# A third hop of a graph kernel that stores its sums per entry, and a fused stage that gathers them beside the node rows

**Trace summary.** The page is one execution under the profiler, slowest core; times in us unless marked ns, Lnnn a source line. Parts: engine busy times, 40 slices in busy tenths (PEclk is TensorE's granted clock), DMA queues, the critical chain, the costliest instruction groups (busy, mean ns, idle before and its releaser), DMA issues. The chain is left out here.

```text
span 5450.1 us, 69662 instructions
## 1 busy us (share of the span) xinstructions
PE 2734.6 (50%) x12793; PEld 1769.3 (32%) x12793; DVE 3633.0 (67%) x13264; ACT 2186.8 (40%) x4741; POOL 3182.4 (58%) x3077
## 2 busy tenths in 40 slices
PE   0000000077788687555554888888833377771111
PEld 0000000044455454333332444444422255551111
DVE  6767655466788787555554888888857677763333
ACT  0000000055566566333333666666645466651111
POOL 5676526655555454777775443433246577767776
PEclk9855555599999999777776999999955599995555
DMA  4565131022466788666663444443435555552222
GB/s 72 104 125 106 9 9 3 14 72 75 119 168 167 139 161 150 126 120 122 116 123 79 114 109 107 115 109 107 96 92 158 134 166 168 167 153 77 83 86 71
DMA packets 865338, 584.89 MB, mean 107 GB/s; under 512 B 191758, under 2 KB 776045, under 8 KB 865224
## 3 DMA queue, kind: packets, MB, share of 16 engines
q1 hardware_dynamic: 545578, 390.64, 24.9%
q0 software_dynamic: 118400, 140.40, 15.8%
q10 hardware_dynamic: 201296, 53.20, 6.3%
HBM read 377.65 MB, written 264.73 MB: 118 GB/s over the span
## 5 line engine op out<-in xcount | busy, mean ns | idle before, releaser
L1555 POOL DMA_INDIRECT b_rows<-node_ext,b_stage x400 | 407.3, 1018 | 583.2 <-POOLq L78 459.3
L1221 POOL DMA_INDIRECT h_rows<-e_rows,h_stage x400 | 407.0, 1017 | 249.0 <-POOLq L78 112.9
L344 PE MATMUL ps_dh<-dxT,w1s 128*128 128x512 f32 x784 | 445.7, 697 | 88.0 <-PEq L78 87.9
L353 PE MATMUL ps_do<-w2s,dh 128*128 128x128 f32 x3136 | 406.2, 283 | 0.0
L1237 POOL DMA_INDIRECT node_ext<-h_outr,h_stage_add x200 | 319.0, 1595 | 132.7 <-POOLq L78 80.8
L353 PEld LDWEIGHTS ps_do<-w2s,dh 128*128 128x128 f32 x3136 | 368.8, 193 | 48.0 <-issue 48.0
L331 ACT ACTIVATE dh<-ps_dh,b1s 128x512 f32<-128x512 f32 x392 | 267.8, 686 | 194.3 <-ACTq L78 193.9
L320 ACT ACTIVATE dn<-dx,db,dr 128x128 f32<-128x128 f32 x784 | 322.4, 481 | 22.9 <-ACTq L78 22.4
L1471 POOL DMA_INDIRECT m_got<-layer_rows,m_stage x200 | 199.6, 998 | 204.7 <-DVE m_stage L1458 118.8
L545 POOL DMA_INDIRECT rec_src<-rb_moved,rb_stage x200 | 198.6, 993 | 193.4 <-POOLq L78 135.6
L1221 POOL DMA_INDIRECT h_rows<-node_ext,h_stage x200 | 200.0, 1000 | 158.9 <-POOLq L78 94.7
(11 more groups left out here) (404 smaller groups left out, 9010.4 us busy)
## 6 DMA issues: line engine op xcount, KB each, us to landing
dx<-in_x SPq DMA_DIRECT2D x196, 256.0 KB
out<-dy SPq DMA_DIRECT2D x196, 256.0 KB, 2.1
node_ext<-in_x ACTq DMA_DIRECT2D x50, 1000.0 KB, 8.5
e_rows<-h_outr SPq DMA_DIRECT2D x100, 256.0 KB
h_keep<-keep_src SPq DMA_DIRECT2D x150, 128.0 KB
h_e1r<-e_rows SPq DMA_DIRECT2D x50, 256.0 KB, 4.4
h_e2r<-e_rows SPq DMA_DIRECT2D x50, 256.0 KB, 5.5
layer_rows<-b_normal SPq DMA_DIRECT2D x50, 256.0 KB
```

Source lines behind the costliest of these rows:

```text
L344: nc.tensor.matmul(ps_dh[c][:], w1s[:, c * D:(c + 1) * D], dxT[s][:], start=True, stop=True)\
L353: last = nc.tensor.matmul(ps_do[:, j * P:(j + 1) * P], dh[s][:, c, j * P:(j + 1) * P], w2s[:, c, :], start=False, stop=(j == TG - 1 and c ...
L1221: gp.indirect_dma_start(rows[s][:, j, :], None, table, bass.IndirectOffsetOnAxis(ap=stage[s][:, j:j + 1], axis=0), bounds_check=bound, oob ...
L1555: gp.indirect_dma_start(rows[par][:, k, j, :], None, node_ext[0:N], bass.IndirectOffsetOnAxis(ap=stage[par][:, k, j:j + 1], axis=0), bound ...
```

**Starting point.**

| | us |
|---|---|
| median of 3 runs | 5404.38 |
| profiled execution, its own time | 5451.77 |
| its span | 5450.1 |
| VectorE busy | 3633.0 (67%) |
| GpSimd busy | 3182.4 (58%) |
| TensorE busy | 2734.6 (50%) |
| ScalarE busy | 2186.8 (40%) |

**Task.**

```python
# layer 0: three hops; an edge carries weight * row of dst into src's node
emb = acc = x
for _ in range(3):
    emb = segment_sum(edge_weight[:, None] * emb[dst], src, N)
    acc = acc + emb
x = layernorm(x + acc / 4)
# layer 1: typed attention over the edges (W_kqv and W_a by node type, rel_att by edge type)
x = layernorm(x + relu(attention(x[src], x[dst], edge_type, by dst)))
# layer 2: 0.5 * x + 0.5 * mean over the edges of x[src], by dst
x = layernorm(x + 0.5 * x + 0.5 * mean_by_dst(x[src]))
# layer 3: two graph convolutions 128 -> 256 -> 128 with self loops
x = layernorm(x + gcn(relu(gcn(x, W1, b1)), W2, b2))
```

**Patch.** The third hop's result goes, by plain stores, to a table `acc_rows` with one row per entry and a row of zeros at the end. `node_ext` stays as loaded and has no spare rows; its fact 2 is now the entry's number counted from 0, with NONE (the row of zeros) as the default, so the hops use it as an index without further arithmetic. In the fused stage GpSimd gathers a group's node rows one step earlier, VectorE copies fact 2 of the landed rows into a list, GpSimd gathers the rows of `acc_rows` by that list, and VectorE adds both before the moments. The preparation drops the index of the scatter.

```diff
-        node_ext = dram("node_ext", (N + EP, XW))
+        node_ext = dram("node_ext", (N, XW))
...
+        acc_rows = dram("acc_rows", (EP + 1, D))
...
-                    nc.gpsimd.memset(tab[:], 0.0)
+                    for k, v in ((0, 0.0), (2, float(NONE)), (3, 0.0)):
+                        nc.gpsimd.memset(tab[:, :, k], v)
...
-                    nc.gpsimd.iota(pos_k[:], pattern=[[HALF * P, 2], [1, P]], base=N, channel_multiplier=P)
-                    nc.gpsimd.iota(entry_k[:], pattern=[[P, NT]], base=1, channel_multiplier=1).then_inc(g_iota, 1)
+                    nc.gpsimd.iota(entry_k[:], pattern=[[P, NT]], base=0, channel_multiplier=1).then_inc(g_iota, 1)
...
-                            bound_add = gp.to_reg(N + EP - 1)
+                        with gp.Fori(0, BODIES) as i:
                             for s in range(2):
-                                nc.gpsimd.memset(outr[s][:], 0.0).then_inc(cleared, 1)
-
-                            def both(i, o, s, nxt, more):
-                                if more:
-                                    gather(s)
-                                gp.wait_ge(copied, 2 * i + (3 + s))
-                                take(gp, add_staged)
-                                for j in range(TG):
-                                    gp.indirect_dma_start(
-                                        node_ext, bass.IndirectOffsetOnAxis(ap=stage_add[s][:, j:j + 1], axis=0),
-                                        outr[s][:, j, :], None, bounds_check=bound_add, compute_op=ALU.add)\
-                                        .then_inc(stored[s], 16)
-
-                            def first(_):
-                                for s in range(2):
-                                    gather(s)
-
-                            skewed(gp, (0, 1), first, both, peel=2)
-                            for s in range(2):
-                                gp.wait_ge(stored[s], 64 * BODIES)
-                        else:
-                            with gp.Fori(0, BODIES) as i:
-                                for s in range(2):
-                                    gather(s)
+                                gather(s)
...
+                        out_rows = e1_rows if first_hop else acc_rows if last_hop else e2_rows
+                        for s in range(2):
+                            sp.nop().then_inc(stored[s], 16)
...
+                            sp.wait_ge(copied, 2 * i + (3 + s))
+                            sp.dma_start(rows_of(out_rows, i, s), outr[s][:]).then_inc(stored[s], 16)
...
-                                V.tensor_copy(k_got[:, bass.ds(tile, TG)], rows[s][:, :, D + 2])
+                                V.tensor_copy(k_pick[:, bass.ds(tile, TG)], rows[s][:, :, D + 2])
...
-                                if not isinstance(i, int) or i:
-                                    dve.wait_ge(stored[s], 64 * i)
-                                V.tensor_copy(stage_add[s][:], k_add[:, bass.ds(i * (2 * TG) + s * TG, TG)])\
-                                    .then_inc(add_staged, 1)
-
-                        skewed(dve, (0, 1), lambda s: front(0, s), both, ch, peel=2, head=1 if last_hop else 0)
-                        if first_hop:
-                            none = scaled[0][:].rearrange("p j f -> p (j f)")[:, 0:NT]
-                            dve.wait_ge(copied, 2 * BODIES + 2)
-                            ch.link(V.tensor_scalar(none, k_got[:, 0:NT], 0.0, float(NONE + 1), ALU.is_equal, ALU.mult))
-                            ch.link(V.scalar_tensor_tensor(out=k_pick[:, 0:NT], in0=k_got[:, 0:NT], scalar=-1.0,
-                                                           in1=none, op0=ALU.add, op1=ALU.add))
-                            ch.close()
+
+                        skewed(dve, (0, 1), lambda s: front(0, s), both, ch, peel=2)
...
+                            act.wait_ge(stored[s], 16 * i + 16)
                             if last_hop:
-                                if not isinstance(i, int) or i:
-                                    act.wait_ge(stored[s], 64 * i)
-                                act.wait_ge(cleared, 2)
                                 take(act, summed)
-                                nc.scalar.activation(outr[s][:, :, 0:D], acc[s][:], ACT.Copy, scale=0.2)\
+                                nc.scalar.activation(outr[s][:], acc[s][:], ACT.Copy, scale=0.2)\
                                     .then_inc(copied, 1)
                             else:
-                                act.wait_ge(stored[s], 16 * i + 16)
...
-            rows = two(sb, st, "b_rows", [P, 2, TG, XW])
+            got_x = two(sb, st, "b_rows", [P, 2, TG, XW])
+            got_acc = two(sb, st, "b_acc", [P, 2, TG, D])
+            rows = two(sb, st, "b_sum", [P, 2, TG, D])
             normal = two(sb, st, "b_normal", [P, 2, TG, D])
             stage = two(sb, st, "b_stage", [P, 2, TG], I32)
+            stage_acc = two(sb, st, "b_stage_acc", [P, 2, TG], I32)
...
-            BEHIND, AHEAD = 3, 4
+            BEHIND, AHEAD = 3, 5
...
+                    bound_acc = gp.to_reg(NONE)
+
+                    def nodes(par, k, landed):
+                        for j in range(TG):
+                            gp.indirect_dma_start(got_x[par][:, k, j, :], None, node_ext,
+                                                  bass.IndirectOffsetOnAxis(ap=stage[par][:, k, j:j + 1], axis=0),
+                                                  bounds_check=bound, oob_is_err=False).then_inc(landed[par], 16)
+
+                    def sums_of_hops(par, k, listed):
+                        take(gp, listed)
+                        for j in range(TG):
+                            gp.indirect_dma_start(got_acc[par][:, k, j, :], None, acc_rows,
+                                                  bass.IndirectOffsetOnAxis(ap=stage_acc[par][:, k, j:j + 1], axis=0),
+                                                  bounds_check=bound_acc, oob_is_err=False)\
+                                .then_inc(acc_got[par], 16)
 
                     def step(i, s):
-                        new, read = near(i, s, 4), near(i, s, 2)
-                        if not new:
-                            return
-                        par = new[1]
-                        if read:
-                            gp.wait_ge(dst_normed, 2 * read[0] + (read[1] + 1))
-                        take(gp, staged)
-                        for k in range(2):
-                            for j in range(TG):
-                                gp.indirect_dma_start(rows[par][:, k, j, :], None, node_ext[0:N],
-                                                      bass.IndirectOffsetOnAxis(ap=stage[par][:, k, j:j + 1], axis=0),
-                                                      bounds_check=bound, oob_is_err=False).then_inc(got[par], 16)
+                        newest, new = near(i, s, 5), near(i, s, 4)
+                        if newest:
+                            take(gp, staged)
+                            nodes(newest[1], 0, src_got)
+                        if new:
+                            sums_of_hops(new[1], 1, dst_listed)
+                        if newest:
+                            nodes(newest[1], 1, dst_got)
+                            sums_of_hops(newest[1], 0, src_listed)
...
-                    def moments(b, par, put_next):
+                    def listed(b, par, k, landed, ok):
+
+                        dve.wait_ge(landed[par], 64 * b + 64)
+                        V.tensor_copy(stage_acc[par][:, k, :], got_x[par][:, k, :, D + 2]).then_inc(ok, 1)
+
+                    def moments(b, par, put_next, read):
                         t = b * (2 * TG) + par * TG
-                        dve.wait_ge(got[par], 128 * b + 128)
+                        dve.wait_ge(acc_got[par], 128 * b + 128)
+                        if read:
+                            dve.wait_ge(dst_normed, 2 * read[0] + (read[1] + 1))
+                        added = []
                         for k in range(2):
-                            for j in range(TG):
-                                last = V.bn_stats(stt[:, k, j, :], rows[par][:, k, j, 0:D])
-                        stats = ch.mark(last)
-                        V.tensor_copy(code[par][:].rearrange("p (k j) -> p k j", k=2), rows[par][:, :, :, D + 1])\
+                            added.append(ch.mark(V.tensor_tensor(rows[par][:, k], got_x[par][:, k, :, 0:D],
+                                                                 got_acc[par][:, k], ALU.add)))
+                        V.tensor_copy(code[par][:].rearrange("p (k j) -> p k j", k=2), got_x[par][:, :, :, D + 1])\
                             .then_inc(code_ok, 1)
-                        V.tensor_copy(c_meta[:, bass.ds(t, TG), :], rows[par][:, 0, :, D:XW])
+                        V.tensor_copy(c_meta[:, bass.ds(t, TG), :], got_x[par][:, 0, :, D:XW])
                         if put_next:
                             put(b + 1, par)
```

(87 more changed lines are left out.)

**Outcome.** New time over old: 0.9904, so faster.

The changed kernel takes 5352.93 us (median of 4, 5345.65 to 5357.24), beside 5403.88 us for the kernel before (median of 4, 5399.7 to 5408.49). The ratio is 0.9904, with a 95% interval of 0.9887 to 0.9921: 51 us less, by the interval 43 to 61 us. The forecast was 5300 us, 104 us less.

A forecast was written before the change was run, and what follows sets the result against it. It took GpSimd to bound the third hop before and the fused stage after, with transfers and VectorE together bounding the new third hop: 5404 - 195 + 90, about 5300 us, range 5235 to 5375.

The forecast's parts named there:

- GpSimd sets the pace of the third hop before.: Third hop before: eight indirect transfers a group cost GpSimd 12.6 us; measured 14.3 us a group, about 697 us in all.
- The third hop goes to 9.7 to 10.5 us a group, bound by transfers and VectorE, 195 us less.: Third hop after: second hop's 7.4 us a group plus two additions and 512 KB of loads, about 500 us.
- GpSimd is full in the fused stage, 22.0 us a group.: Fused stage: sixteen gathers take 20.8 us of GpSimd; 22.0 us a group against 20.3, 85 us more over 50 groups.
- VectorE's additions of the gathered sums to the node rows cost a part.: Fused stage: two 0.68 us additions and two small copies, about 1.9 us of VectorE a group, some falling into its waits.
- 5 us for a longer start: Start of the fused stage: 5 us more, counted beside the 85 us over 50 groups.
- -195 and +90: Whole kernel: third hop 195 us less, fused stage 90 us more, from 5404 to about 5300 us.

**Why the prediction was right about the way and wrong about half the gain.**

The cause of the 51 us is a trade between two stages. The third hop lost its accumulating scatters and with them GpSimd as its limit: 740 to 560 us by the traces. The fused stage got sixteen indirect gathers a group in place of eight and now has a full GpSimd: 1098 to 1219 us. With the third hop's change alone and the old fused stage the kernel took 0.9663 of the time before (182 us less at 5404), with both parts 0.9904. So the gain is some 182 us and the price some 130, each good to 10 or 15 us; the traces say 180 and 121.

- *GpSimd sets the pace of the third hop before.* Right. It was busy for 148 of 200 us with four gathers of 1.00 us and four accumulating scatters of 1.56 to 1.60 us a group, one behind the other: 12.6 of 14.0 us a group with the gaps, the rest waiting for sums to scatter. With the scatters made plain, 1.01 us each, the hop fell from 740 to 670 us; with them gone from GpSimd it fell to 560. How much of the last 110 us is their own issue time and how much the order in which gathers stand behind scatters that wait for sums was not separated.
- *The third hop goes to 9.7 to 10.5 us a group, bound by transfers and VectorE, 195 us less.* Slightly too good (10.67 us, 180 less), and the named limit was wrong. With the loads of the first two hops' sums left out, 109 GB/s in place of 158, the hop kept its pace (561 us). So transfers are not the limit, and VectorE, busy for 249 of 350 us, isn't full either. What holds the hop was read from the trace and not tested: a round through ScalarE, VectorE and TensorE. ScalarE's copy of the sums must wait for the addition of the earlier hops, 2.4 us a group that the second hop doesn't have, and the dense path's next rows stand behind that copy. TensorE idles as long, and its wide matmuls take 940 ns in the mean at a granted clock of 0.82, where the second hop has 611 ns at 1.00. The prediction took the second hop's pace as the base and added only the work of the additions and loads, not this wait.
- *GpSimd is full in the fused stage, 22.0 us a group.* Right: gathers were 1.38 us apart, 22.1 us for sixteen, and residuals came 21.8 us apart against 20.3 before, 74 us over 49 groups where 85 had been forecast. That it is the number of gathers is shown twice: with the eight added gathers fetching a quarter of their bytes the stage stayed at 1223 us, with twelve gathers in place of sixteen it fell from 1219 to 1165.
- *VectorE's additions of the gathered sums to the node rows cost a part.* Right that they cost something, but by another way than forecast. Without them the stage fell by 26 us of its 121, GpSimd still being full: its gathers came 1.346 instead of 1.379 us apart, with fewer long ones among them (last section). With twelve gathers and a GpSimd that waits a quarter of the time the residuals stood 21.1 us apart, 0.8 above before, so something else stands close behind GpSimd, VectorE (89% busy) or the longer way of a group; which of them was not separated.
- *"5 us for a longer start" of the fused stage.* This is the term that was most mis-sized: it measured 47 us, from the first gather to the first residual. Before, the start of the fused stage runs ahead of its steady state. Eight gathers take GpSimd some 10 us, there is little other work yet, and the first moments of groups come 13, 8 and 19 us apart. After, each of these steps waits for sixteen gathers.

The first moments before (start us, duration us):

```profile
2921.85 1.64 DVE L1661 BATCH_NORM_STATS2 b_stt<-b_rows 128x6 f32<-128x128 f32 x8 [12.59 <-DMA b_rows<-node_ext,b_stage]
...
2934.73 1.64 DVE L1661 BATCH_NORM_STATS2 b_stt<-b_rows 128x6 f32<-128x128 f32 x8 [9.43 <-DMA b_rows<-node_ext,b_stage]
...
2942.84 1.65 DVE L1661 BATCH_NORM_STATS2 b_stt<-b_rows 128x6 f32<-128x128 f32 x8 [0.69 <-DMA b_rows<-node_ext,b_stage]
...
2961.84 1.64 DVE L1661 BATCH_NORM_STATS2 b_stt<-b_rows 128x6 f32<-128x128 f32 x8
```

and the additions ahead of the moments, after:

```profile
2726.51 1.29 DVE L1633 TENSOR_TENSOR b_sum<-b_rows,b_acc 128x512 f32<-128x512 f32 x2
...
2748.00 1.28 DVE L1633 TENSOR_TENSOR b_sum<-b_rows,b_acc 128x512 f32<-128x512 f32 x2
...
2769.05 1.29 DVE L1633 TENSOR_TENSOR b_sum<-b_rows,b_acc 128x512 f32<-128x512 f32 x2
...
2791.01 1.33 DVE L1633 TENSOR_TENSOR b_sum<-b_rows,b_acc 128x512 f32<-128x512 f32 x2
```

They are 21 to 22 us apart from the first on: a pipeline five steps deep fills at the pace of its fullest engine. With twelve gathers the first residual came 19 us sooner, without VectorE's additions only 1 us.

Together: 15 us less gain in the third hop, 42 us more at the start, 11 us less in the pace. The forecast of 104 us less by a sum of -195 and +90 becomes -180 and +121, or -59, and 51 were timed.

**What to carry to other kernels.**

Indirect transfers moved to an engine that seemed half idle are priced by their count and not their bytes (here 1.3 us of GpSimd each), and once that engine is full the price falls due twice: in the steady pace, and in the start of the stage, whose steps used to be shorter than the steady ones. A stage that loses its limit doesn't run at its neighbour's pace either: look for the chain that is next, at the clock that TensorE will be granted there, and ask of every added operation which engine's next work stands behind it in order, not only how long it takes. Where two engines stand close behind one another, a run that relieves one of them shows only a part of the price, so relieve each alone.

**What the runs showed of the hardware.**

- An indirect transfer of 128 rows costs GpSimd 1.00 us and a gap of 0.30 us. The row's width made no difference (997 ns for 512 bytes, 997 for 128), nor did the direction (992 ns for a plain scatter). Only the accumulating scatter took longer, 1559 ns at the median.
- A gather is longer beside certain VectorE instructions. In 1000 us of the fused stage after (2750 to 3750), 105 of 725 gathers took over 1.15 us, 49 us more in sum, about 1.1 us a group. All 105 overlap one of four instructions of 512 columns that read two tiles from SBUF: 25 the additions (of 79 gathers that overlap one), 36 the masks `b_hT` (of 77), 30 the subtraction `b_gap` (of 44), 14 the scan `b_nm` (of the 43 that overlap it and not the scan before it). Two neighbours of one group, from the timeline after:

```profile
3308.53 1.00 POOL L1508 DMA_INDIRECT b_acc<-acc_rows,b_stage_acc  x1 [0.31 <-issue]
3308.54 1.28 DVE L1696 TENSOR_TENSOR_SCAN b_es<-b_fade,b_es,b_grow 128x512 f32<-128x512 f32 x1
3309.73 1.26 DVE L1699 TENSOR_TENSOR_SCAN b_nm<-b_fade,b_nm,b_pm 128x512 f32<-128x512 f32 x1
3309.83 1.96 POOL L1508 DMA_INDIRECT b_acc<-acc_rows,b_stage_acc  x1 [0.30 <-issue]
```

  Two scans alike in form, the first beside a gather of 1.00 us, the second beside one of 1.96. Without the additions 1000 us hold 68 long gathers instead of 105, and the spacing of gathers fell from 1.379 to 1.346 us, 0.5 us a group, which is all of the 26 us that the stage then gained. The Trainium skill, page "GPSIMD Engine Reference", section "Specifications", says that GpSimd shares its SBUF interfaces with VectorE and that instructions with two SBUF inputs contend for them. The long gathers agree with it; the first scan (`b_es`) and the scan `b_top`, beside which none of 43 and of 44 gathers was long, show that it doesn't hold for every such pair. The runs don't tell why.
